# First 30 chunks' small work reordered, last self term behind the last product

### What is the reference?

```python
def ref(x, adj, W, b):            # x 8192x128, adj 8192x8192, W 128x256, all float32
    h = maximum(layernorm(x), 0.0)             # (x - mean) / sqrt(var + 1e-5)
    neigh = adj @ h
    return x + h @ W[:, :128].T + neigh @ W[:, 128:].T + b
```

### What was edited?

PARTS joins tiles 4 to 7 into one group. The load of x tiles 4 to 7 stands ahead of chunk 1's and no longer ahead of chunk 3's; those of tiles 8 to 11, 12 to 15 and 16 to 23 stand ahead of chunks 8, 16 and 23 (before: 6, 12 and 18). The moments of tiles 4 to 7 are taken between the low parts of chunks 0 and 1. A group's h is made behind two casts, half of its tiles behind each, where all of it was behind one. The order in which chunk 1 is split and multiplied becomes half by half, also for its low part. The last group's self term stands behind the last chunk's products, not ahead of them. The arithmetic is the same.

```diff
@@ -44,21 +44,29 @@
 
 
 BATCHES = [(0, 4), (4, 8), (8, 12), (12, 16)] + [(a, a + 8) for a in range(16, TILES, 8)]
-GATHER = {1: (4, 6), 2: (6, 8), 6: (8, 10), 10: (10, 12), 14: (12, 14), 17: (14, 16)}
-GATHER.update({20 + 2 * n: (16 + 2 * n, 18 + 2 * n) for n in range(4)})
+
+GATHER = {7: (8, 9), 8: (9, 11), 9: (11, 12), 14: (12, 13), 15: (13, 14), 17: (14, 16)}
+GATHER.update({23: (16, 17), 24: (17, 18), 25: (18, 20), 26: (20, 22), 27: (22, 24)})
 for first in range(24, TILES, 8):
     GATHER.update({2 * first - 19 + 2 * n: (first + n, first + n + 1) for n in range(8)})
-GATHERED = {i: max(c for c, (a, b) in GATHER.items() if b <= BATCHES[i][1]) for i in range(1, len(BATCHES))}
-INVERT_AT = {i: c + (2 if i < 4 else 1) for i, c in GATHERED.items()}
-X_AT = {3: 1, 6: 2, 12: 3, 18: 4} | {2 * BATCHES[i][0] - 21: i for i in range(5, len(BATCHES))}
-
-PARTS = [(0, 1), (1, 2), (2, 4), (4, 6), (6, 8)] + [(a, a + PER) for a in range(8, TILES, PER)]
+GATHERED = {i: max(c for c, (a, b) in GATHER.items() if b <= BATCHES[i][1]) for i in range(2, len(BATCHES))}
+INVERT_AT = {1: 4, 2: 12, 3: 19, 4: 29} | {i: GATHERED[i] + 1 for i in range(5, len(BATCHES))}
+X_AT = {1: 1, 8: 2, 16: 3, 23: 4} | {2 * BATCHES[i][0] - 21: i for i in range(5, len(BATCHES))}
+
+PARTS = [(0, 1), (1, 2), (2, 4)] + [(a, a + PER) for a in range(4, TILES, PER)]
 AHEAD = 2 * PER
+
+NORMAL_AT = {t: 2 * a - 2 if a < 4 * PER and t < (a + b) // 2 else 2 * a - 1 for a, b in PARTS[2:] for t in range(a, b)}
 
 NORMS_AT = 122
 CONSTS_AT = 60
 
 HALVED = 2
+
+
+def pieces(c):
+
+    return ((0, 2), (2, 4)) if c < HALVED else ((0, 4),)
 
 
 def count(c):
@@ -229,16 +237,12 @@
 
         @block.scalar
         def _(act):
-            def split_half(n):
-                half = slice(n % 2 * CHUNK // 2, (n % 2 + 1) * CHUNK // 2)
-                act.wait_ge(raw_loaded[n // 2], loads(n // 2))
-                nc.scalar.copy(a_hi[:, n // 2, half], raw[:, n // 2, half]).then_inc(hi_ready, 1)
-
-            def split_hi(c):
+            def cast(c, first, last):
+                part = slice(first * BANK, last * BANK)
                 act.wait_ge(raw_loaded[c % RAW], loads(c))
                 if c >= HI:
                     act.wait_ge(chunk_used, c - HI + 1)
-                nc.scalar.copy(a_hi[:, c % HI, :], raw[:, c % RAW, :]).then_inc(hi_ready, 1)
+                nc.scalar.copy(a_hi[:, c % HI, part], raw[:, c % RAW, part]).then_inc(hi_ready, 1)
 
             def root(i):
                 a, b = BATCHES[i]
@@ -249,23 +253,26 @@
                 return nc.scalar.activation(place, base[:, t, :], ACT.Relu, bias=shift[:, t:t + 1],
                                             scale=rstd[:, t:t + 1])
 
-            def normalise(k):
+            def high_of(t):
+                act.wait_ge(norm_ready, 1)
+                normal(h_hi[:, t, :], t).then_inc(h_hi_ready, 1)
+
+            def full_of(t):
+                act.wait_ge(norm_ready, 1)
+                normal(h[:, t, :], t).then_inc(h_ready, 1)
+
+            def normalise(t, k):
                 a, b = PARTS[k]
-                place = slice(a % AHEAD, a % AHEAD + b - a)
-                i = [n for n, (first, last) in enumerate(BATCHES) if first <= a < last][0]
-                act.wait_ge(norm_ready, i + 1)
-                if b > AHEAD:
-
-                    act.wait_ge(h_lo_ready, sum(last <= b - AHEAD for _, last in PARTS))
-                if b - a == 1:
-                    normal(h_hi[:, a, :], a).then_inc(h_hi_ready, 1)
-                    normal(h[:, a, :], a).then_inc(h_ready, 1)
-                else:
-                    for t in range(a, b):
-                        mm = normal(h[:, t % AHEAD, :], t)
+                if t == a:
+                    act.wait_ge(norm_ready, 1 + [n for n, (first, last) in enumerate(BATCHES) if first <= a < last][0])
+                    if b > AHEAD:
+
+                        act.wait_ge(h_lo_ready, sum(last <= b - AHEAD for _, last in PARTS))
+                mm = normal(h[:, t % AHEAD, :], t)
+                if t == b - 1:
                     mm.then_inc(h_ready, 1)
                     act.wait_ge(h_ready, k + 1)
-                    nc.scalar.copy(h_hi[:, a:b, :], h[:, place, :]).then_inc(h_hi_ready, 1)
+                    nc.scalar.copy(h_hi[:, a:b, :], h[:, a % AHEAD:a % AHEAD + b - a, :]).then_inc(h_hi_ready, 1)
 
             def bring_sum(q):
                 act.wait_ge(chunk_used, summed(q))
@@ -280,20 +287,24 @@
                 nc.scalar.activation(ht_hi[:], scaled, ACT.Relu).then_inc(ht_hi_ready, 1)
 
             root(0)
-            split_half(0)
-            normalise(0)
-            split_half(1)
-            split_half(2)
-            normalise(1)
-            split_half(3)
-            for c in range(HALVED, CHUNKS):
-                split_hi(c)
+            cast(0, 0, 2)
+            high_of(0)
+            full_of(0)
+            cast(0, 2, 4)
+            high_of(1)
+            cast(1, 0, 2)
+            cast(1, 2, 4)
+            full_of(1)
+            for c in range(2, CHUNKS):
+                for first, last in pieces(c):
+                    cast(c, first, last)
                 for i in range(1, len(BATCHES)):
                     if c == INVERT_AT[i]:
                         root(i)
                 for k, (a, b) in enumerate(PARTS):
-                    if k >= 2 and c == max(2, 2 * a - 2):
-                        normalise(k)
+                    for t in range(a, b):
+                        if c == NORMAL_AT.get(t):
+                            normalise(t, k)
                 if c == 80:
                     act.wait_ge(consts_loaded, 3 * 16)
                     nc.scalar.copy(w_hi[:], w[:]).then_inc(w_hi_ready, 1)
@@ -312,20 +323,16 @@
         def _(dve):
             nc.vector.memset(a_lo[:, 1, 0:BANK].bitcast(F32), 0.0).then_inc(zeros_ready, 1)
 
-            def split_lo(c):
-                dve.wait_ge(hi_ready, count(c))
-                if c >= LO:
+            def low(c, first, last):
+                part = slice(first * BANK, last * BANK)
+
+                dve.wait_ge(hi_ready, count(c) - (last < PER))
+                if c == 1:
+
+                    dve.wait_ge(warmed, 1)
+                elif c >= LO:
                     dve.wait_ge(chunk_used, c - LO + 1)
-                nc.vector.tensor_tensor(a_lo[:, c % LO, :], raw[:, c % RAW, :], a_hi[:, c % HI, :].bitcast(F32),
-                                        ALU.subtract).then_inc(lo_ready, 1)
-
-            def half_lo(n):
-                c, half = n // 2, slice(n % 2 * CHUNK // 2, (n % 2 + 1) * CHUNK // 2)
-                dve.wait_ge(hi_ready, n + 1)
-                if n == 2:
-
-                    dve.wait_ge(warmed, 1)
-                nc.vector.tensor_tensor(a_lo[:, c, half], raw[:, c, half], a_hi[:, c, half].bitcast(F32),
+                nc.vector.tensor_tensor(a_lo[:, c % LO, part], raw[:, c % RAW, part], a_hi[:, c % HI, part].bitcast(F32),
                                         ALU.subtract).then_inc(lo_ready, 1)
 
             def gather(a, b):
@@ -401,31 +408,37 @@
                                                op0=ALU.add, op1=ALU.add).then_inc(out_ready, 1)
 
             dve.wait_ge(x_loaded[0], 16)
-            gather(*BATCHES[0])
+            gather(0, 4)
             add_eps(0)
             invert(0)
-            half_lo(0)
+            dve.wait_ge(x_loaded[1], 16)
+            gather(4, 5)
+            low(0, 0, 2)
             normalised_lo(0)
-            half_lo(1)
-            half_lo(2)
+            gather(5, 6)
+            low(0, 2, 4)
+            gather(6, 7)
+            low(1, 0, 2)
+            low(1, 2, 4)
+            gather(7, 8)
+            add_eps(1)
             normalised_lo(1)
-            half_lo(3)
-            for c in range(1, CHUNKS):
-                if c >= HALVED:
-                    split_lo(c)
+            for c in range(2, CHUNKS):
+                for first, last in pieces(c):
+                    low(c, first, last)
                 if c in GATHER:
                     a, b = GATHER[c]
-                    for i in range(1, len(BATCHES)):
+                    for i in range(2, len(BATCHES)):
                         if a == BATCHES[i][0]:
                             dve.wait_ge(x_loaded[i], 16)
                     gather(a, b)
                 for i in range(1, len(BATCHES)):
-                    if c == GATHERED[i]:
+                    if c == GATHERED.get(i):
                         add_eps(i)
                     if c == INVERT_AT[i]:
                         invert(i)
                 for k, (a, b) in enumerate(PARTS):
-                    if k >= 2 and c == max(2, 2 * a - 1 - (a == 2)):
+                    if k >= 2 and c == 2 * a - 1:
                         normalised_lo(k)
                 if c == 81:
                     dve.wait_ge(w_hi_ready, 1)
@@ -450,19 +463,22 @@
 
         @block.tensor
         def _(pe):
-            def high(c, terms):
```

(43 more changed lines are left out.)

### What did one profiled run look like?

The page is one execution under the profiler, slowest core; times in us unless marked ns, Lnnn a source line. Parts: engine busy times, 40 slices in busy tenths (PEclk is TensorE's granted clock), DMA queues, the critical chain, the costliest instruction groups (busy, mean ns, idle before and its releaser), DMA issues.

```text
span 732.7 us, 8329 instructions
## 1 busy us (share of the span) xinstructions
PE 726.3 (99%) x3185; PEld 597.9 (82%) x3185; DVE 671.1 (92%) x547; ACT 541.5 (74%) x386; POOL 57.5 (8%) x35
## 2 busy tenths in 40 slices
PE   8999999999999999999999999999999999999998
PEld 6778888888888888888888888888888888888886
DVE  7999999999999999998899998999999999999985
ACT  7788777887778788777777666677666776667663
POOL 0000000000000000001020220112202122021200
PEclk9999999999999999999999999999999999999999
DMA  9999999999999999998999999999999999999991
GB/s 372 418 420 420 404 405 414 376 411 413 368 420 388 407 398 392 379 394 323 422 420 391 402 384 393 382 378 410 371 392 385 381 399 378 386 412 380 370 384 47
DMA packets 42919, 281.82 MB, mean 385 GB/s; under 512 B 5280, under 2 KB 5792, under 8 KB 10112
## 3 DMA queue, kind: packets, MB, share of 16 engines
q1 hardware_dynamic: 41680, 277.37, 95.4%
q0 software_dynamic: 1200, 3.93, 1.3%
HBM read 277.02 MB, written 4.26 MB: 384 GB/s over the span
## 4 chain that ended last, share of the span: by engine, by line
PE 96%; DVE 1%; ACT 1%; DMA 1%; issue 0%; SPq 0%; ACTq 0%
PE bank L464 31%; PE bank L455 31%; PE bank L458 31%; DVE a_lo L319 1%; DMA raw<-adj_in 1%; ACT a_hi L235 1%; PE bank L492 0%; PE bank L475 0%; PE bank L494 0%; PE bank L477 0%; PE bank L493 0%; PE bank L476 0%; ACT a_hi L241 0%; DVE a_lo L328 0%; DVE strip_sb L447 0%
## 5 line engine op out<-in xcount | busy, mean ns | idle before, releaser
L319 DVE TENSOR_TENSOR a_lo<-raw,a_hi 128x2048 fp32r<-128x2048 f32 x254 | 584.2, 2314 | 46.3 <-PE bank L464 30.4
L241 ACT CAST a_hi<-raw 128x2048 fp32r<-128x2048 f32 x254 | 484.8, 1916 | 169.4 <-PE bank L464 132.4
L464 PE MATMUL bank<-a_lo,h_hi 128*128 128x512 f32 x1020 | 273.5, 390 | 0.6 <-DVE a_lo L319 0.6
L455 PE MATMUL bank<-a_hi,h_hi 128*128 128x512 f32 x1016 | 271.6, 389 | 0.0
L458 PE MATMUL bank<-a_hi,h_lo 128*128 128x512 f32 x1016 | 271.6, 389 | 0.0
L464 PEld LDWEIGHTS bank<-a_lo,h_hi 128*128 128x128 f32 x1020 | 190.8, 188 | 42.4 <-DVE a_lo L319 3.3
L458 PEld LDWEIGHTS bank<-a_hi,h_lo 128*128 128x128 f32 x1016 | 190.7, 188 | 39.6
L455 PEld LDWEIGHTS bank<-a_hi,h_hi 128*128 128x128 f32 x1016 | 190.7, 188 | 39.6
L221 POOL PARTITION_BROADCAST base<-base x16 | 48.8, 3052 | 448.5 <-DMA base<-norms 337.4
L249 ACT ACTIVATE h<-base,shift,rstd 128x128 f32<-128x128 f32 x64 | 26.6, 484 | 0.0
L228 POOL DMA_DIRECT2D out<-strip_sb x15 | 8.5, 568 | 199.3 <-DVE strip_sb L400 199.3
(11 more groups left out here) (52 smaller groups left out, 108.8 us busy)
## 6 DMA issues: line engine op xcount, KB each, us to landing
raw<-adj_in SPq DMA_DIRECT2D x256, 1024.0 KB, 7.4
strip_sb<-x_t_in SPq DMA_DIRECT2D x16, 256.0 KB, 7.1
out<-strip_sb POOLq DMA_DIRECT2D x15, 256.0 KB, 6.7
base<-x_in SPq DMA_DIRECT2D x6, 512.0 KB, 8.7
base<-x_in SPq DMA_DIRECT2D x4, 256.0 KB, 9.3
base<-norms SPq DMA_DIRECT2D x16, 4.0 KB
out<-strip_sb SPq DMA_DIRECT2D x2, 128.0 KB, 1.8
w<-w_t_in SPq DMA_DIRECT2D x2, 64.0 KB, 6.1
```

What stands on the lines that cost most here:

```text
L241: nc.scalar.copy(a_hi[:, c % HI, :], raw[:, c % RAW, :]).then_inc(hi_ready, 1)
L319: nc.vector.tensor_tensor(a_lo[:, c % LO, :], raw[:, c % RAW, :], a_hi[:, c % HI, :].bitcast(F32), ALU.subtract).then_inc(lo_ready, 1)
L455: nc.tensor.matmul(bank[:], h_hi[:, tile, :], a_hi[:, c % HI, n * BANK:(n + 1) * BANK], start=first, stop=False)
L464: mm = nc.tensor.matmul(bank[:], h_hi[:, tile, :], a_lo[:, c % LO, n * BANK:(n + 1) * BANK], start=False, stop=last)
```

### How fast was the old version?

| what | value |
|---|---|
| time, median of three runs | 735.36 us |
| the profiled execution, its time and its span | 734.65 us, 732.7 us |
| TensorE busy | 726.3 us, 99% of the span |
| VectorE busy | 671.1 us, 92% |
| ScalarE busy | 541.5 us, 74% |
| granted TensorE clock | 1.00 |
| share of DMA engines busy, 0 to 10, 10 to 20, 20 to 30, 30 to 40 us | 0.82, 1.02, 1.01, 1.02 |
| HBM read and written | 277.02 MB, 4.26 MB |
| chain that ended last, by engine | PE 96%, DVE 1%, ACT 1%, DMA 1% |

### What did the forecast say?

The prediction took TensorE to bound the kernel, busy for 99% of the span. From 735.36 us it took 0.9 (chunks 9 to 17), 0.6 (end) and 0.1 (start), giving 733.8 us, range 732.8 to 735.0.

### Faster or slower?

Change in run time: -0.17%.

| | before | after |
|---|---|---|
| time, median of 11 runs each, same chip | 734.8 us (734.25 to 735.54) | 733.46 us (732.71 to 734.79) |
| ratio | | 0.9983, 95% interval 0.9975 to 0.9991 |
| span of the profiled execution | 732.7 us | 731.4 us |
| TensorE, VectorE, ScalarE busy | 726.3, 671.1, 541.5 us | 726.1, 673.0, 541.9 us |

The account below looks back on a forecast made before the run.

Parts of the forecast that it names:

- TensorE sets the pace at 2.72 us per chunk of the matrix, and only pauses can come back: Whole kernel: TensorE is busy 99% of the span; reordering small work can return only idle time and broken pace.
- Up to chunk 9 the change saves nothing: Start to chunk 9: the stream of loads decides; TensorE takes up chunk 9's low part within 0.1 us of 35.50.
- The 0.1 us that the sum gave to the start: Start of the kernel: the last 0.1 us subtracted in the sum, though little was expected to be saved for good.
- About 0.9 us less between chunk 9 and 17: Chunks 9 to 17: 22.75 us where 21.76 would do; about 0.9 of this 1.0 us should come back.
- the later loads of x: Chunks 9 to 17: tiles 12 to 15 of x no longer stand ahead of chunks 12 to 15; no separate size.
- the finer moments: Chunks 9 to 17: moments come one tile at a time; no separate size.
- the halved h: Chunks 9 to 17: the normalising of a group is halved; no separate size.
- The end, 0.6 us: Last chunk: six half-width matmuls, 0.72 us, fill TensorE's idle time and run about 0.1 us past it; 0.6 us saved.
- The strongest way to the other side: Chunks 0 to 5: VectorE late and never caught up, about 1.5 us more, 735.9 us; no chance of its own given.
- The sum: Whole kernel: 735.36 - 0.9 - 0.6 - 0.1 = 733.8 us.
- the larger of its chances: Whole kernel: faster by over 0.2%, chance 0.52, against 0.44 for within 0.2%.

### Why was the prediction right, and where it was not?

The median time fell by 1.34 us, from 734.8 to 733.46. The main cause is two pauses of TensorE that were taken away. The larger, 0.74 us, is the end: six matmuls that stood ahead of the last chunk's products now run while ScalarE copies. The other, 0.53 us, is the pause behind chunk 14, where ScalarE made the h of four tiles (1.65 us) and its cast (0.62 us) in one piece behind one cast of a chunk. With the halving of h alone in the kernel before, chunks 9 to 17 took 22.22 us instead of 22.75 (0.53 less), and the time was 734.32 us against 734.79. With it alone undone in the kernel after (loads of x and moments being back already) they took 22.74 instead of 22.21, and the time was 733.94 against 733.44. The effect lies behind chunk 14: from its a_lo products (h_hi with a_lo, a chunk's last four) to chunk 17's it is 8.69 to 8.74 us in the three traces with h in one piece, and 8.16 us in the four with h in halves where ScalarE did not have to wait for its moments. The halving reaches tiles 2 to 15 only; from tile 16 on h stays in one piece, one chunk later.

The pause in the kernel before, from the cast of chunk 14 to the late a_lo products of chunk 15:

```profile
44.26 1.92 ACT L241 CAST a_hi<-raw 128x2048 fp32r<-128x2048 f32 x1 [0.57 <-DMA raw<-adj_in]
...
46.08 1.65 ACT L249 ACTIVATE h<-base,shift,rstd 128x128 f32<-128x128 f32 x4
...
47.76 0.62 ACT L268 CAST h_hi<-h 128x512 fp32r<-128x512 f32 x1
...
48.29 5.52 ACT L241 CAST a_hi<-raw 128x2048 fp32r<-128x2048 f32 x3
...
50.23 2.29 DVE L319 TENSOR_TENSOR a_lo<-raw,a_hi 128x2048 fp32r<-128x2048 f32 x1 [0.74 <-ACT a_hi L241]
...
52.57 1.19 PE L464 MATMUL bank<-a_lo,h_hi 128*128 128x512 f32 x4 [0.15 <-DVE a_lo L319]
```

- TensorE sets the pace at 2.72 us per chunk of the matrix, and only pauses can come back: right. Where nothing disturbs it the products stand 2.72 us apart in all the traces.
- Up to chunk 9 the change saves nothing, since the loads decide when chunk 9 is ready: right for the kernel after. Its a_lo products started at 35.50 us before and at 35.64 after, counted from chunk 1's 22.50 and 22.54 us later. Up to chunk 8 the new order was 0.15 us ahead (19.63 us from chunk 1's, before: 19.78), and lost 0.19 us at chunk 9, where TensorE now waited. In the kernel before there was no such pause (2.72 us between chunks 8 and 9), as the pause ahead of chunk 3 (3.33 us instead of 2.72) had already put TensorE back. With 256 KB of x taken out from ahead of chunk 9 its cast came 0.94 us earlier, and the pause at chunk 9 was gone. The 0.1 us that the sum gave to the start was not there.
- About 0.9 us less between chunk 9 and 17: right in kind, somewhat too large. It was 0.76 us. Chunks 10 and 11 come 2.85 and 2.82 us behind the one ahead of them, and this is the after-effect of waits at chunks 9 and 10: behind a late weight load the four products take 1.03 and 1.00 us to the next group's start instead of 0.91. All the others stand 2.72 us apart.
- What makes up those 0.76 us: here a step fell short. The prediction named the later loads of x first, the finer moments second and the halved h last, and gave no sizes. The halved h is worth 0.53 us, the largest part. Putting the loads of x back where they stood took 0.22 us away in the trace and nothing that the times show (733.51 against 733.46 us, measured in two comparisons); putting the moments back as well took nothing more (22.21 us both times). The landing that the loads delay was covered: a chunk's cast came 0.65 us later, yet the a_lo products of the chunks behind were mostly not waiting for it.
- The end, 0.6 us, as 0.72 for six matmuls less 0.1 by which they run past ScalarE's copies: right in kind, somewhat too small. The six did run past the pause, by 0.09 us, but this comes back at once. The last projections started behind a wait of 0.46 us before and start without one now, and VectorE's last sum follows their start after 0.64 us instead of 0.74. From the a_lo products of the last chunk but one to that sum it is 5.73 us in both traces with the six matmuls at their old place and 4.99 us in all six with them moved, 0.74 less. The time with the end alone moved (734.14 us against 734.95, ratio 0.9983 to 1.0001) agrees but can't show it by itself.
- The strongest way to the other side, VectorE late from chunks 0 to 5: it didn't happen. VectorE waited 0.40 us for the second load of x, and chunk 2's a_lo products came 3.12 us behind chunk 1's (before: 2.72), but chunk 3's came 2.86 us behind (before: 3.33), and chunk 9's wait for its load would have swallowed a lateness of a few tenths in any case.
- The sum: 1.6 us less was forecast, 1.34 measured. The forecast 733.8 us stood on 735.36 for the kernel before, whose median over 11 runs is 734.8. Taken from there the same terms give 733.2 us, 0.3 below what was measured; the gain was forecast too large and the start too high, and the two errors partly cancel. That 733.8 us came so near is in part luck. The measured 0.17% also lies just short of the 0.2% beyond which the forecast put the larger of its chances.

The ledger from the traces of before and after: 0.74 (end) + 0.58 (chunks 14 to 17) + 0.18 (chunks 9 to 14) - 0.04 (start) = 1.46 us. The long stretch between chunk 17 and the last chunk but one is not in it: it took 665.49 us before and 665.62 after, and 665.05 to 666.13 us in all eight traces, where it varies by pauses that come and go (at 350 to 375 us for the most part). So one execution of each kernel can't tell 1.46 from the medians' 1.34 us, whose interval is 0.7 to 1.8 us. The smallest part is the least certain. From chunk 9 to 14 it is 13.94 to 14.06 us in the six traces where x of tiles 12 to 15 is loaded ahead of chunk 12, and 13.83 and 13.72 us in the two where it is loaded ahead of chunk 16. So the later loads are worth 0.1 to 0.2 us there, which the times do not show.

The Trainium skill, in "TensorE: Matmul & The Clock Gate", section "Architectural detail: the array is 16× 32×32, not 1× 128×128", says that ScalarE and VectorE work through their queues in strict order. The traces here agree: chunk 15's data were there (with h halved alone its cast starts without a wait for its load), but the cast began at 48.29 us in the kernel before, only when the 2.2 us of h ahead of it were through, and at 47.05 us when only half of them stood there.

The Trainium skill, in "DMA: Bandwidth & Descriptors", section "Queues, rings and completion order", says that each DMA engine takes the descriptors of a ring in their order. The runs agree: a 256 KB load ahead of a chunk moved the chunk's cast by 0.65 us at chunk 12, and its removal moved it by 0.94 us at chunk 9, where executions of like kernels differ by up to 0.35 us.

### What carries over to other kernels?

When one engine sets the pace and the others feed it with little slack, the length of the longest single piece of side work between two feeding steps matters more than its total: 2.2 us behind one cast stopped TensorE, the same work behind two casts did not. Ahead of a point where the loads decide, a better order gives nothing that lasts (22.50 us from chunk 1 to 9 before, 22.54 after); look for the last such point first, and count what is gained only from there. A final step that doesn't depend on the last data belongs into the pause behind the last products, if it is hardly longer than that pause: here 0.72 us of matmuls moved there gave 0.74 us. And measure a moved step up to the last result that hangs on it, as what it seems to cost at one engine can come back at the next.

### What did the runs show of the hardware?

A wait of TensorE costs more than its length. In the timeline of the kernel after, around the late a_lo of chunks 9 and 10:

```profile
35.63 0.76 PEld L480 LDWEIGHTS bank<-a_lo,h_hi 128*128 128x128 f32 x4 [0.45 <-DVE a_lo L335]
35.64 1.19 PE L480 MATMUL bank<-a_lo,h_hi 128*128 128x512 f32 x4
...
36.44 0.88 PEld L471 LDWEIGHTS bank<-a_hi,h_hi 128*128 128x128 f32 x4
36.67 1.08 PE L471 MATMUL bank<-a_hi,h_hi 128*128 128x512 f32 x4
...
38.46 0.76 PEld L480 LDWEIGHTS bank<-a_lo,h_hi 128*128 128x128 f32 x4 [0.23 <-DVE a_lo L335]
38.49 1.17 PE L480 MATMUL bank<-a_lo,h_hi 128*128 128x512 f32 x4
...
39.49 1.07 PE L471 MATMUL bank<-a_hi,h_hi 128*128 128x512 f32 x4
```

The first weight load starts 0.01 us ahead of its matmul, where it is 0.23 us in the group behind (36.44 and 36.67), and the four matmuls take 1.03 us to the next group's start instead of 0.91. So this wait adds 0.12 us to its own length; the kernel before shows the same 1.03 us behind its two longest pauses (19.05 to 20.08 and 52.57 to 53.60 us). At chunk 10 the matmuls are not late at all (37.58 + 0.91 = 38.49 us), only their weight load is, 0.03 us ahead instead of 0.23, and still the group takes 1.00 us. The Trainium skill, in "TensorE: Matmul & The Clock Gate", section "Architectural detail: the array is 16× 32×32, not 1× 128×128", says that TensorE can pull a weight load ahead of matmuls under way; the 0.23 us agrees with it, and at the wait for a_lo the weight load came only 0.01 us ahead, though its own operand is h_hi, since it stood behind the wait too.

And such pauses are nearly invisible in the busy time of the matmuls: from 35 to 60 us TensorE was busy for 24.85 us in the kernel before and 24.98 after, 0.13 us apart, though it got 0.6 us further. These are the answers of the view by stretches, for before and for after (columns: stretch, its length, busy time and instructions of TensorE, its weight loads, VectorE, ScalarE and GpSimd, granted clock, share of the DMA engines, GB/s):

```profile
35.00:60.00 25.00, 24.85 (x107) 19.48 (x107) 23.74 (x31) 20.93 (x20) 0.00 (x0) 1.00 1.02 421
```

```profile
35.00:60.00 25.00, 24.98 (x110) 20.23 (x109) 24.51 (x29) 20.80 (x18) 0.00 (x0) 1.00 1.01 419
```

The counts, 107 against 110 matmuls started 0.227 us apart, show it where the busy time of the matmuls doesn't, and so does the busy time of the weight loads, 19.48 against 20.23 us.
